# Three mixtures of experts, each turned from four stages into one block that gathers its rows by an inverse list and adds its results by an indirect transfer

**Profiler page.** How to read it: one execution, slowest core, us unless ns; L and a number is a source line. 1 busy time by engine, 2 the same in 40 slices (tenths; PEclk the granted TensorE clock), 3 DMA queues, 4 the chain that set the end, 5 groups by cost and what they waited for, 6 DMA issues and landing times. The chain is left out here.

```text
span 2227.5 us, 39359 instructions
## 1 busy us (share of the span) xinstructions
PE 1730.7 (78%) x12785; PEld 1619.1 (73%) x12785; DVE 1444.0 (65%) x2748; ACT 1074.2 (48%) x1803; POOL 457.6 (21%) x524
## 2 busy tenths in 40 slices
PE   7896981899961747999999819999946785199991
PEld 4795881899961725899999719999944674199991
DVE  4655662688856566999999825655534696256663
ACT  2423320898840323676776506666623332066660
POOL 0101104111122001133232040101030352411114
PEclk9998995899985978999999859999978897599996
DMA  1261233466211401000000042522010220322402
GB/s 50 92 207 44 79 108 130 145 249 241 78 43 43 146 28 45 14 27 21 19 26 14 1 168 77 182 96 85 24 49 27 70 77 2 135 102 92 160 31 84
DMA packets 53411, 184.29 MB, mean 83 GB/s; under 512 B 9995, under 2 KB 26337, under 8 KB 45773
## 3 DMA queue, kind: packets, MB, share of 16 engines
q1 hardware_dynamic: 37100, 141.30, 18.2%
q0 software_dynamic: 16224, 41.91, 5.9%
HBM read 148.56 MB, written 34.61 MB: 82 GB/s over the span
## 5 line engine op out<-in xcount | busy, mean ns | idle before, releaser
L941 PE MATMUL expert_pup<-expert_rows_t,expert_up 128*128 128x128 f32 x4432 | 517.6, 277 | 8.0 <-issue 4.0
L941 PEld LDWEIGHTS expert_pup<-expert_rows_t,expert_up 128*128 128x128 f32 x4432 | 510.0, 194 | 9.8 <-issue 7.4
L1085 DVE TENSOR_TENSOR expert_down<-weights_down,expert_down 128x2048 fp32r<-128x2048 f32 (+1 forms) x95 | 202.3, 2129 | 175.5 <-ACT expert_down L1011 175.5
L58 PE MATMUL expert_pout<-expert_down,expert_h_t 128*128 128x256 f32 x702 | 206.2, 294 | 2.4 <-ACT expert_y L985 1.3
L60 PE MATMUL expert_pout<-expert_down,expert_h_t 128*128 128x256 f32 x702 | 198.3, 282 | 0.0
L59 PE MATMUL expert_pout<-expert_down,expert_h_t 128*128 128x256 f32 x702 | 198.3, 282 | 0.0
L1541 ACT CAST heads_att_t<-heads_turned 128x512 fp32r<-128x512 f32 (+1 forms) x352 | 131.8, 462 | 107.0 <-PE heads_turned L1489 107.0
L1118 POOL DMA_DIRECT2D slot_out<-expert_y x95 | 51.7, 544 | 638.6 <-ACT expert_y L985 440.4
L1011 ACT CAST expert_down<-weights_down 128x2048 fp32r (+1 forms) x95 | 168.2, 1771 | 13.8 <-PE expert_pout L60 13.8
L907 ACT COPY expert_up<-weights_up 128x1800 f32 (+2 forms) x95 | 160.5, 1689 | 1.6
L1611 DVE TENSOR_TENSOR heads_att_t<-heads_turned,heads_att_t 128x512 fp32r<-128x512 f32 (+1 forms) x352 | 158.7, 512 | 0.0
(11 more groups left out here) (317 smaller groups left out, 4092.3 us busy)
## 6 DMA issues: line engine op xcount, KB each, us to landing
weights_down<-in_w_down SPq DMA_DIRECT2D x24, 1024.0 KB, 4.9
weights_up<-in_w_up SPq DMA_DIRECT2D x16, 1028.0 KB, 4.9
weights_up<-in_w_up SPq DMA_DIRECT2D x8, 2048.0 KB, 7.7
att_adj<-in_adj_rows SPq DMA_DIRECT2D x22, 704.0 KB, 4.0
weights_up<-in_w_up SPq DMA_DIRECT2D x8, 1536.0 KB, 6.4
expert_rows<-slot_rows POOLq DMA_DIRECT2D x95, 128.0 KB, 2.3
slot_out<-expert_y POOLq DMA_DIRECT2D x95, 128.0 KB, 2.0
slot_rows<-zeros SPq DMA_DIRECT2D x10, 1024.0 KB, 10.7
```

The source lines that it names most:

```text
L58: pe.matmul(out, lh, rh, start=start, stop=False)
L941: ins = pe.matmul(pup[b][k][:, (m - m0) * P:(m - m0 + 1) * P], up[u][:, w:w + P], rows_t[u][:, c, :], start=(c == 0), stop=(c == DC - 1))
L1085: dve.tensor_tensor(low[:, :].unsqueeze(1), weights.down[:, bass.ds(side, 1), 0:KH * D], high[:, :].bitcast(F32).unsqueeze(1), ALU.subtrac ...
```

**Old kernel.**

| what | us |
|---|---|
| time, median of 3 runs (2232.0 to 2233.17) | 2232.11 |
| span of the profiled execution | 2227.5 |
| first mixture: first scatter issued; first row load of the experts issued; last result stored; end of the mixture's last VectorE addition | 356.5; 392.1; 648.7; 705.7 |
| second mixture: first row load of the experts issued; last result stored; last gather issued | 1332.4; 1640.0; 1674.9 |
| third mixture: first scatter issued; first row load of the experts issued; last result stored; last gather issued | 1913.5; 1949.1; 2182.5; 2217.5 |

**Reference program.**

```python
xn = layernorm(x)
top, which = top_k(gate(xn), 2)              # two of 16, 8 and 8 experts for each token
for e in experts:                            # hidden size 1024, 1024, 768
    h = relu(xn @ W1[e] + b1[e])             # first mixture
    h = silu(xn @ W1[e]) * (xn @ W3[e])      # second and third
    y += share[e] * (h @ W2[e] (+ b2[e]))
x = x + layernorm(xn + y) * gamma + beta     # first mixture
x = x + y                                    # second and third; the third gives the output
```

**Change tried.** The four stages of a mixture become one block without a barrier inside. Scores, picks and ranks are as before in content, with the running sum over tiles made by one scan and two products. From each token's slot number (column and row in the slots' table) VectorE and GpSimd make one-hot matrices, and two rounds of 22 products turn them into a table of token numbers and a table of shares by slot. Rows stay in token order in DRAM (`tok`); every slot gathers its 128 rows by one indirect transfer. An accumulator in DRAM (`acc`) starts as the tokens; every slot's result, scaled by its share, is added to it by one indirect transfer that adds, and each waits until the one before it has landed. Unused places of a slot point at 128 spare rows. At the end the accumulator is read back, or copied to the output. The 22 scatters, the 22 gathers, the sums on VectorE after them and the zeroing of the slots' buffers are gone. `rows_used`, `y_ready` and the order of TensorE's products over slots are unchanged.

```diff
-        project_stage(nc, g, f"gate{n}", g.x, True, d[f"w_gate{n}"], E, logits,
-                      d_bias=d.get(f"b_gate{n}"), xn=xn, known=known)
-        with ExitStack() as loaded:
-            weights = Weights(nc, loaded, f"weights{n}", H, d[f"w_up{n}"], d[f"w_down{n}"], d.get(f"b_down{n}"))
-            route_stage(nc, g, f"route{n}", E, S, logits, xn, d["slot_rows"][n], g.cleared[n], weights, r, over_all)
-            expert_stage(nc, g, f"expert{n}", E, H, gated, S, d["slot_rows"][n], d["slot_out"][n], weights, r)
-        if n == 0:
-            combine_stage(nc, g, f"combine{n}", d["slot_out"][n], r, xn, d["gamma"], d["beta"])
-        else:
-            combine_stage(nc, g, f"combine{n}", d["slot_out"][n], r, result=result)
+    tok, acc = (x[n][0:NP + P, :] for x in (d["slot_rows"], d["slot_out"]))
...
+        def all_added(eng):
+            eng.wait_ge(y_added[0], 16 * (S - S // 2))
+            eng.wait_ge(y_added[1], 16 * (S // 2))
+
+        def bring_back(eng, groups):
+
+            all_added(eng)
+            for b in groups:
+                k0, k1 = BACK[b]
+                if result is None:
+                    into = (xn if n == 0 else g.x)[:, k0:k1, :]
+                    eng.dma_start(into, acc_tiles[:, k0:k1, :]).then_inc(reloaded[b], 16)
+                else:
+                    r0, r1 = k0 * P, min(k1 * P, N)
+                    eng.dma_start(result[r0:r1, :], acc[r0:r1, :]).then_inc(written, 16)
...
+            if n:
+                sp.dma_start(acc_tiles[:, 0:NT, :], g.x[:, :, :]).then_inc(acc_stored, 16)
+            else:
+                sp.dma_start(gain[:, :], d["gamma"].to_broadcast([P, D])).then_inc(params_in, 16)
+                sp.dma_start(offset[:, :], d["beta"].to_broadcast([P, D])).then_inc(params_in, 16)
+                sp.wait_ge(rows_ready, NT)
+                sp.dma_start(acc_tiles[:, 0:NT, :], xn[:, :, :]).then_inc(acc_stored, 16)
+            sp.wait_ge(weights.up_in, 16)
+            weights.load_up(sp, 1, 1)
+            sp.wait_ge(weights.down_in, 16 * weights.parts)
+            weights.load_down(sp, 1, 1)
...
+            bring_back(sp, (0, 2))
...
+            pe.matmul(pcount[:, 0:E], g.ones_r[:, :], upto_tile[:, :, NT - 1], start=True, stop=True).then_inc(counted, 1)
+            pe.matmul(ppos[:, 0:NT * E], g.ones_r[:, :], upto_tile[:, :, :].rearrange("p e n -> p (e n)"),
+                      start=True, stop=False)
+            pe.matmul(ppos[:, 0:NT * E], g.before_less[:, :], either[:, :, :].rearrange("p e n -> p (e n)"),
+                      start=False, stop=True).then_inc(ranked, 1)
+
+            def per_slot(out, moving, count):
+                for k in range(2):
+                    for i in range(NT):
+                        m = rows_of(i)
+                        ins = pe.matmul(out, in_row[0:m, k, i, :], moving(m, k * NT + i),
+                                        start=(k == 0 and i == 0), stop=(k == 1 and i == NT - 1))
+                ins.then_inc(count, 1)
+
+            pe.wait_ge(spread, 2)
+            pe.wait_ge(in_row_dve, 1)
+            pe.wait_ge(in_row_pool, NT)
+            per_slot(pid[:, 0:W], lambda m, ki: token_col[0:m, ki, :], ids_found)
+            pe.wait_ge(shares_spread, 1)
+            per_slot(pshare[:, 0:2 * W], lambda m, ki: share_col[0:m, :, ki, :], shares_found)
...
+                        act.dma_start(tok_tiles[:, k0:k1, :], xn[:, k0:k1, :]).then_inc(tok_stored, 16)
...
+                act.mul(y[u][:, :], pout[:, 0:D], slot_share[:, bass.ds(j, 1)]).then_inc(y_ready, 1)
...
+            if gated:
+                act.wait_ge(shares_ready, 1)
+            last = tiles(act, S, body)
+            if gated:
+                result_out(last)
+            bring_back(act, (1, 3))
...
+            dve.tensor_tensor_scan(upto_tile[:, :, :].rearrange("p e n -> p (e n)"),
+                                   g.carry[:, 0:E, :].rearrange("p e n -> p (e n)"),
+                                   either[:, :, :].bitcast(F32).rearrange("p e n -> p (e n)"), 0.0, ALU.mult, ALU.add) \
+               .then_inc(picked, 1)
...
+            done[0] += 2
+            dve.tensor_scalar(row_i[:, :, :], slot_i[:, :, :], P - 1, None, ALU.bitwise_and).then_inc(step, 1)
+            dve.tensor_scalar(col_i[:, :, :], slot_i[:, :, :], P.bit_length() - 1, None, ALU.arith_shift_right) \
+               .then_inc(step, 1)
+            dve.wait_ge(step, done[0])
+            done[0] += 1
+            dve.tensor_copy(row_f[:, :, :], row_i[:, :, :]).then_inc(step, 1)
+            then(dve.tensor_copy(col_f[:, :, :], col_i[:, :, :]))
+
+            dve.sem_inc(spread, 1)
+            done[0] += 1
+            dve.tensor_tensor(token[:, :, :], each(g.token_base[:, :], 2), row_f[:, :, :], ALU.subtract).then_inc(step, 1)
+            flat = "p k n -> p (k n)"
+            then(dve.tensor_tensor(in_col[:, :, :], each(g.iota[:, 0:W], 2 * NT), over(col_f[:, :, :].rearrange(flat), W),
+                                   ALU.is_equal))
+            dve.tensor_tensor(token_col[:, :, :], in_col[:, :, :], over(token[:, :, :].rearrange(flat), W), ALU.mult) \
+               .then_inc(spread, 1)
+            dve.tensor_tensor(in_row[:, 0, :, :], each(g.iota[:, :], NT), over(row_f[:, 0, :], P), ALU.is_equal) \
+               .then_inc(in_row_dve, 1)
...
+            dve.sem_inc(table_ready, 1)
+            dve.wait_ge(ids_found, 1)
+            dve.tensor_scalar(ids[:, :], pid[:, 0:S], g.spare_row[:, 0:1], None, ALU.add).then_inc(ids_ready, 1)
...
+            for part, of in enumerate((share_high[:, :, :].bitcast(F32), share_low[:, :, :])):
+                ins = dve.tensor_tensor(share_col[:, part, :, :], in_col[:, :, :], over(of.rearrange(flat), W), ALU.mult)
+                then(ins)
+            dve.sem_inc(shares_spread, 1)
+            dve.sem_inc(up_dve, 1)
+            dve.sem_inc(down_dve, 1)
...
+            def shares_out():
+                dve.wait_ge(shares_found, 1)
+                then(dve.tensor_reduce(slot_share[:, :], pshare[:, 0:2 * W].rearrange("p (a s) -> p s a", a=2), AX, ALU.add))
+                dve.sem_inc(shares_ready, 1)
+
+            def result_out(t):
+                j, s, u = t
+                dve.wait_ge(down_used[u], s + 1)
+                dve.wait_ge(y_added[u], 16 * s)
+                dve.scalar_tensor_tensor(y[u][:, :], pout[:, 0:D], slot_share[:, bass.ds(j, 1)], down_bias[u][:, :],
+                                         ALU.mult, ALU.add).then_inc(y_ready, 1)
...
+            for b, (k0, k1) in enumerate(BACK):
+                dve.wait_ge(reloaded[b], 16)
+                for i in range(k0, k1):
+                    done[0] += 1
+                    dve.bn_stats(g.stats[:, i, :], (xn if n == 0 else g.x)[:, i, :]).then_inc(step, 1)
+            dve.wait_ge(step, done[0])
+            if n == 0:
+                for i in range(NT):
+                    done[0] += 1
+                    dve.bn_aggr(mv[:, i, :], g.stats[:, i, :]).then_inc(step, 1)
+                dve.wait_ge(step, done[0])
+                inverse_root()
+                dve.wait_ge(params_in, 32)
+                dve.wait_ge(offset_added, NT)
+                for i in range(NT):
+                    done[0] += 1
+                    dve.scalar_tensor_tensor(xn[:, i, :], xn[:, i, :], mv[:, i, 0:1], gain[:, :], ALU.subtract, ALU.mult) \
+                       .then_inc(step, 1)
+                for i in range(NT):
+                    dve.wait_ge(step, done[0] - NT + i + 1)
+                    dve.scalar_tensor_tensor(g.x[:, i, :], xn[:, i, :], rstd[:, i:i + 1], g.x[:, i, :],
+                                             ALU.mult, ALU.add).then_inc(joined, 1)
+                dve.wait_ge(joined, NT)
...
+            pool.wait_ge(spread, 1)
+            for i in range(NT):
+                pool.tensor_scalar(in_row[:, 1, i, :], g.iota[:, :], row_f[:, 1, i:i + 1], None, ALU.is_equal) \
+                    .then_inc(in_row_pool, 1)
+
+            def fetch(j):
+                u = j % 2
+                pool.indirect_dma_start(
+                    out=rows[u][:, :], out_offset=None, in_=tok[:, :],
+                    in_offset=bass.IndirectOffsetOnAxis(ap=ids[:, j:j + 1], axis=0)).then_inc(rows_in[u], 16)
+
+            def add(j):
+                u = j % 2
+                pool.wait_ge(y_ready, j + 1)
+                if j:
+                    pool.wait_ge(y_added[1 - u], 16 * ((j - 1) // 2 + 1))
+                pool.indirect_dma_start(
+                    out=acc[:, :], out_offset=bass.IndirectOffsetOnAxis(ap=ids[:, j:j + 1], axis=0),
+                    in_=y[u][:, :], in_offset=None, compute_op=ALU.add).then_inc(y_added[u], 16)
+
+            pool.wait_ge(ids_ready, 1)
+            pool.wait_ge(tok_stored, 64)
+            fetch(0)
+            fetch(1)
+            pool.wait_ge(acc_stored, 32)
+            if n == 0:
+                pool.wait_ge(params_in, 32)
+            for j in range(S):
+                if j < S - 2:
```

(153 more changed lines are left out.)

689 lines of the change are left out of this document (425 added, 264 removed).

**After the run.** The kernel now needs 5.9% less time.

The changed kernel takes 2097.19 us (median of 4 runs, 2093.97 to 2107.74) where the kernel before took 2232.06 in the same comparison: a ratio of 0.941, 95% interval 0.9385 to 0.9435. The profiled execution is the slowest of the four (2107.74 us); a second profile of the same kernel, among the experiments, has a span of 2091.7 us.

What follows compares the result with a forecast made beforehand. TensorE paces the expert loops and idles between them while GpSimd issues indirect transfers serially. Savings of 57 (starts), 15 (one block) and 83 (ends), less 10 for contention, make 145: 2232 - 145 = 2087 us, range 2055 to 2135.

Steps and rivals of the forecast that it cites:

- End of a mixture: From last result to mixture's end: one last add and a copy replace 22 gathers, saving 83 us over three mixtures.
- Ranks and scores in one block: Before the known slots: one block, a scan and earlier picks save some 5 us per mixture, 15 in all.
- Start of a mixture: From known slots to first up product: 19 us saved in each mixture, 57 in all, mostly by replacing 22 scatters.
- about 22 us: Mixture's start: one-hot matrices, two rounds of products, shares and ScalarE's weight copies take this instead of 41 us.
- Loops: Expert loops: GpSimd's issues stay far under a slot's 7 to 9 us; 10 us counted for contention with VectorE and weights' loads.
- adds that land in a few us more fit too: Expert loops: plain stores land in 2.0 to 6.6 us, and adds landing a few us later still fit a slot.
- The strongest way to the other side: Expert loops: adds waiting for each other, at 10 us each, pace 95 slots, costing 190 us; chance of slower 0.06.

**Why the prediction was right in sum and wrong in two of its terms.**

The forecast was 2087 us, in a range of 2055 to 2135; the kernel took 2097.19, and 2094.89 in a second set of runs. The direction and the mechanism were right. That the sum came within 10 us is in part luck: the starts of the mixtures saved 15.5 us less than forecast and the loops lost 6 to 16.5 more, while the ends saved 10.9 more.

**The main cause.** Each mixture had two stretches in which TensorE stood idle while GpSimd issued 22 indirect transfers one after another, at 1.26 to 1.27 us each. The change takes these 132 issues out of the exposed stretches and puts 190 others, nearly all, inside the expert loops, where GpSimd had been idle. With plain stores and 22 gathers put back at the end of each mixture, and nothing else, the kernel took 2159.03 us in place of 2094.89, and the three ends 124.3 us in place of 50.7. With 22 scatters put back at the start, the three starts took 118.8 us and the kernel 2134.99, against 68.7 and 2085.57 for the same kernel with the list. The scatters ran beside the work for the list there and took 10.7 us longer than in the kernel before, so not all of these 50 us are the old way's price.

**End of a mixture: forecast 83 us saved, measured 93.9.** The end is what follows the last slot's result. The step, one last add and a copy in place of 22 gathers, held: in the third mixture the two took 12.5 us, where I had counted 17. The gathers and sums are 73.6 us of the gain; what the rest is, the barrier ahead of them or the scaling, no run shows.

**Ranks and scores in one block: forecast 15 us, measured 14.5.** The sum held and its parts did not: 5 us were counted in each mixture, and the first gained 1.1 us, the second and third 6.7 each.

**Start of a mixture: forecast 57 us saved, measured 41.5.** The start runs from the known slots to the first up product. The step "about 22 us" for the list (the table of token numbers by slot, from which every slot gathers its rows) was mis-sized: it took 24.7, 28.4 and 27.6. The two rounds of products were 4.9 us each as counted. The one-hot matrices, put at about 5 us, held the first product for about 10, because GpSimd's eleven builds took 8.9 to 9.4 us: 0.602 us each in the median, which makes 6.6, and single ones up to 2.585 beside VectorE. With them on VectorE the starts fell to 68.7 us in all and the kernel by 9.3. In the two gated mixtures ScalarE's copies begin only after the shares (1860.26 for the third), so they come on top, as counted; in the first they do not, and its start is the shortest.

**Loops: forecast 10 us lost, measured 26.5 in one profile and 16 in the other, nearly all of it in the first mixture.** The failed step was "adds that land in a few us more fit too". They fit in the second and third mixtures. In the first, a slot takes 6.8 us, and while weights were loading single adds landed 8.9 us after issue. Each add waits until the one before has landed, the next gather stands behind it on GpSimd, and TensorE runs out of rows. With a second accumulator, so that an add did not wait for its neighbour, the first loop took 259.8 us in place of 267.4; with the weights' loads cut down and every wait kept, 254.1; with plain stores, 253.9; it had been 251.1. So about 8 of the 16 us go with the wait for the neighbour, which the forecast had put at nothing.

Most of the rest lies in the first eleven slots, ahead of any such wait. There GpSimd also adds the layer's offset between an add and the next gather. The addition took 2.76 us in the median, the gather behind it landed 5.6 us after issue, and TensorE waited 5.9 us for rows; with the second accumulator it still waited 6.5. That wait fell to 0.5 us with small loads, where gathers landed in 3.8, and to 1.7 us with plain stores, where the additions took 0.747. So here the loss wants both a gather that goes out late and one that lands late. It is contention with VectorE and the weights' loads, for which the forecast had put down its 10 us. No run left the additions out, so how much is theirs alone stays open.

The Trainium skill, in "DMA: Bandwidth & Descriptors", section "Queues, rings and completion order", says that each DMA engine takes turns between the queues it has work for, packet by packet. The trace agrees in kind: an add's longest landing went from 8.9 to 4.4 us when the loads of weights became small. Its "Rules for kernel authors" say that an accumulating transfer must wait for an earlier one that touches the same bytes; no run here shows what happens without that wait.

The strongest way to the other side, that adds of 10 us pace all the slots, named the right mechanism: the typical landing was 3.8 us, and only a part of the first loop came near it.

**What to carry to other kernels.**

In these runs indirect transfers issued one after another held GpSimd for 1.26 to 1.27 us each, whatever stood idle behind them; inside the loop an adding one took 1.59 us in the median. Put such issues inside a loop that another engine paces, even if they become more, and look for engine time in the exposed stretch only. Before a chain of transfers that wait for each other is put into a loop, set the slot's time against their landing beside the loop's own loads, not against their landing alone. When a list is made by engines in parallel, time its slowest maker: here moving eleven small builds in each mixture from GpSimd to one more VectorE instruction gave 9.3 us.

**What the runs showed of the hardware that was not expected.**

GpSimd's work stretched beside VectorE's by far more than I had allowed for. The same addition of 128x256 numbers took 0.742 us at the least, 2.772 in the median and 3.452 at the most; a one-hot build of 128x128 took 0.602 in the median and up to 2.585; the issue of an indirect gather took 0.940 at the least and 2.117 in the median. The changed kernel's views on three of GpSimd's tiles (ns min/median/max, first and last start us):

```profile
L1953 POOL TENSOR_SCALAR mix_in_row<-iota,mix_row_f x33: 593/602/2585, 356.6 to 1844.9; 128x128 fp32r<-128x128 f32 x33
```

```profile
L1985 POOL TENSOR_TENSOR x<-x,mix_offset x11: 742/2772/3452, 383.7 to 464.9; 128x256 f32<-128x256 f32 x11
```

```profile
L1958 POOL DMA_INDIRECT mix_rows<-slot_rows,mix_ids x95: 940/2117/3473, 371.6 to 2069.1; - x95
```

What a slow gather waited for can be read from the timeline. In every slot of the first loop VectorE makes one subtraction of 2.29 us for the down weights:

```profile
479.32 2.29 DVE L1899 TENSOR_TENSOR mix_down<-mix_w_down,mix_down 128x2048 fp32r<-128x2048 f32 x1 [0.94 <-ACT mix_down L1699]
...
479.92 2.56 POOL L1958 DMA_INDIRECT mix_rows<-slot_rows,mix_ids  x1 [0.30 <-issue]
```

From 470 to 640 us of this profile 15 gathers ran into it, and all of them ended 0.85 to 0.87 us after it did, however early they had begun; the eight others took 0.99 to 1.45 us. In the second profile of the same kernel 14 gathers ran into it and with two accumulators 23, and every one ended 0.85 to 0.87 us after it.

The Trainium skill, in "SBUF — State Buffer", section "SBUF: two separate sides", says that VectorE, in instructions of certain forms, and GpSimd share one pair of ports as an exclusive lock, so that the one that starts second waits until the other's instruction ends. These durations agree with it in kind; no run here took VectorE's work away to show that the lock is the cause. VectorE's own one-hot instruction took 1.614 to 1.618 us in all three mixtures, beside GpSimd's builds, and 1.617 to 1.619 without them.
